# Zero products on TensorE, and a new order of a few instructions on ScalarE and VectorE, in a two-layer sequence kernel

**Trace summary.** One profiled execution on the slowest core, in us unless ns is written; L12 is line 12 of the kernel. 1 busy time (PEld: TensorE's weight loads), 2 busy tenths in 40 slices (PEclk: granted clock), 3 DMA queues, 4 the chain that ended last, 5 costly groups with the idle time before them and its releaser, 6 DMA issues.

```text
span 286.7 us, 5279 instructions
## 1 busy us (share of the span) xinstructions
PE 272.1 (95%) x1773; PEld 223.1 (78%) x1773; DVE 220.7 (77%) x471; ACT 175.2 (61%) x618; POOL 159.9 (56%) x239
## 2 busy tenths in 40 slices
PE   8699989989999998969999999999999999999993
PEld 7588878667697786754979697978878696977993
DVE  5895999898997869882799699969888774975701
ACT  2409584967628868662896688578677863540333
POOL 4967943993898765746377758666956110110112
PEclk9899999999999999995999999999999999999999
DMA  6980000002996000940059008500940493097102
GB/s 186 404 238 12 1 0 0 0 2 95 419 421 251 0 0 5 392 195 2 0 202 392 1 7 342 247 0 23 422 185 2 160 402 104 22 410 234 37 2 73
DMA packets 14874, 42.23 MB, mean 147 GB/s; under 512 B 1792, under 2 KB 9600, under 8 KB 10752
## 3 DMA queue, kind: packets, MB, share of 16 engines
q1 hardware_dynamic: 14560, 41.83, 38.7%
q10 hardware_dynamic: 288, 0.07, 0.1%
HBM read 39.53 MB, written 2.36 MB: 146 GB/s over the span
## 4 chain that ended last, share of the span: by engine, by line
PE 69%; DVE 16%; DMA 5%; ACT 5%; issue 2%; POOL 1%; SPq 1%; POOLq 0%; DVEq 0%; ACTq 0%
PE ps L644 33%; PE ps L521 6%; PE ps L617 5%; PE ps L597 5%; PE ps L606 4%; PE ps L640 4%; PE ps L630 4%; DMA first<-gates 3%; PE ps L549 3%; DMA third<-in_fwd 2%; DVE third L1616 2%; DVE second L1434 2%; PE ps L571 1%; PE ps L481 1%; DVE stats L1502 1%
## 5 line engine op out<-in xcount | busy, mean ns | idle before, releaser
L644 PE MATMUL ps<-w_out,third 128*128 128x128 f32 x704 | 89.6, 275 | 0.1
L644 PEld LDWEIGHTS ps<-w_out,third 128*128 128x128 f32 x704 | 83.9, 192 | 0.5 <-DVE third L1616 0.5
L1616 DVE TENSOR_TENSOR third<-ps,first 128x512 f32<-128x512 f32 x88 | 54.2, 682 | 2.9 <-DMA first<-gates 2.6
L876 ACT ACTIVATE first<-ps 128x512 f32<-128x512 f32 x32 | 19.1, 597 | 29.7 <-PE ps L597 16.9
L1226 POOL TENSOR_TENSOR ve<-ssq,eps 128x4 f32<-128x4 f32 x15 | 3.0, 201 | 58.9 <-ACT xy L908 58.8
L644 PE MATMUL ps<-w_out,second 128*128 128x128 f32 x192 | 26.7, 275 | 0.0
L640 PEld LDWEIGHTS ps<-w_out,first 128*128 128x128 f32 x128 | 20.5, 192 | 6.7 <-issue 6.7
L640 PE MATMUL ps<-w_out,first 128*128 128x128 f32 x128 | 24.7, 275 | 0.0
L644 PEld LDWEIGHTS ps<-w_out,second 128*128 128x128 f32 x192 | 24.0, 192 | 0.0
L1604 DVE TENSOR_TENSOR first<-ps,first 128x512 f32<-128x512 f32 x16 | 11.0, 688 | 16.6 <-PE ps L606 15.5
L521 PE MATMUL ps<-second,third 128*128 128x256 f32 x96 | 22.3, 381 | 0.8 <-issue 0.8
(11 more groups left out here) (247 smaller groups left out, 615.7 us busy)
## 6 DMA issues: line engine op xcount, KB each, us to landing
first<-gates SPq DMA_DIRECT2D x32, 1024.0 KB, 8.5
out<-xy SPq DMA_DIRECT2D x7, 256.0 KB, 3.5
xy<-in_L_attn_x SPq DMA_DIRECT2D x2, 512.0 KB, 8.0
w_out<-in_L_ffn_w SPq DMA_DIRECT2D x2, 512.0 KB
third<-in_inv SPq DMA_DIRECT2D x1, 896.0 KB, 8.9
xy<-in_L_attn_x SPq DMA_DIRECT2D x2, 384.0 KB, 8.4
third<-in_fwd SPq DMA_DIRECT2D x2, 256.0 KB, 5.2
third<-in_fwd SPq DMA_DIRECT2D x1, 384.0 KB, 7.5
```

The costliest lines, as they stand in the source:

```text
L644: last_ = mm(target[:, at], hs[(EXPERTS * n + e) % 16][:, at], w_out[l][:, 1 + e], start=False, stop=(e == EXPERTS - 1))
L876: run(sil[kind], gate_ps[:], ACT.Silu).then_inc(silu_done, 1)
L1616: tt(hs[(EXPERTS * n + e) % 16], rows[:], wbc[n % 2][:, e], MUL).then_inc(scaled, 1)
```

**Starting point.**

| what | value |
|---|---|
| median of 3 runs | 284.14 us (284.12 to 285.81) |
| span of the profiled execution | 286.7 us |
| TensorE busy | 272.1 us (95%) |
| VectorE busy | 220.7 us (77%) |
| ScalarE busy | 175.2 us (61%) |
| GpSimd busy | 159.9 us (56%) |
| chain that ended last, by engine | PE 69%, DVE 16%, DMA 5%, ACT 5% |

**Reference program.**

```
x: (4 batches, 1024 tokens, 128 channels)
y = irfft(rfft(x, 2048) * rfft(t, 2048))[:1024]      # L0: long convolution, 512 taps
x = layernorm(x + y)
x = layernorm(x + ffn(x))                            # L0
y = real(causal conv with ph^t * init + last * ph^(t+1))   # L1: a decaying complex recurrence
x = layernorm(x + y)
x = layernorm(x + ffn(x))                            # L1

ffn(x): shared = swiglu(x @ w_shared_in) @ w_shared_out
        probs  = softmax(x @ w_gate + bias);  top 2 of 8 experts keep their probability
        hid    = swiglu(x @ w1);  routed = sum_e weight[:, e] * (hid @ w2[e])
        return shared + routed
```

**Modification.** TensorE multiplies the zero tile five times more, after the filter's first two blocks. ScalarE copies the channels of both units 6 and 7 ahead of the squares of layer 1's unit 0; before, the squares stood between the two copies. The second part of batch 2's route (the choice of the second expert and the gates) stands ahead of the scaled rows of unit 3, and no longer behind the third of them. The first four instructions of half 1's forward transform stand between the spectra products of half 0; they came after all six.

```diff
@@ TensorE
             filter_block(0)
             filter_block(1)
+            keep_running(5)
             pe.wait_ge(fwd_made, 4)
             filter_block(2)
@@ ScalarE, slot(n)
-                if n in TURN_SLOT:
-                    copy_channels(1, TURN_SLOT[n][0])
+                for k in TURN_SLOT.get(n, ()):
+                    copy_channels(1, k)
                 if 0 <= n - 3 < GROUPS:
                     squares3(n - 3)
-                if n in TURN_SLOT:
-                    copy_channels(1, TURN_SLOT[n][1])
@@ VectorE, forward_transform(half, piece)
-                if piece == 0:
+                if piece == "differences":
                     have(0)
                     tt(at("d06", "d24"), low, high, SUB).then_inc(step, 1)
+                if piece == "sums":
                     tt(at("E", "D"), low, high, ADD).then_inc(step, 1)
+                if piece == "odd":
                     have(1)
                     tt(at("s15"), x[1], x[5], ADD).then_inc(step, 1)
                     tt(at("d15"), x[1], x[5], SUB).then_inc(step, 1)
+                if piece == 0:
                     own("d15")
@@ VectorE, slot(n)
                     route_first(ROUTE_SLOT[n - 1])
-                    between[2] = lambda: route_second(ROUTE_SLOT[n - 1])
+                    route_second(ROUTE_SLOT[n - 1])
@@ VectorE, the program
-            forward_transform(0, 0)
-            forward_transform(0, 1)
-            forward_transform(0, 2)
-            forward_transform(0, 3)
-            for i in range(BLOCKS):
-                multiply_spectra(0, i)
+            for piece in ("differences", "sums", "odd", 0, 1, 2, 3):
+                forward_transform(0, piece)
+            multiply_spectra(0, 0)
+            multiply_spectra(0, 1)
+            forward_transform(1, "differences")
+            multiply_spectra(0, 2)
+            forward_transform(1, "sums")
+            multiply_spectra(0, 3)
+            forward_transform(1, "odd")
+            multiply_spectra(0, 4)
+            multiply_spectra(0, 5)
             forward_transform(1, 0)
             forward_transform(1, 1)
```

**Forecast.** TensorE was taken to bound both stretches, through gaps and the clock after them: 284.1 - 2.1 (start) - 5.2 (middle) - 0 (route) = 276.8 us. It predicted 277.0 us, range 274.5 to 280.5, faster by over 1% at 0.92.

**After the run.** The edit saved 1.0% of the run time.

The changed kernel takes 281.47 us (median of 14 launches, 280.6 to 285.07), the kernel before 284.27 us (14 launches, 283.13 to 287.07). The ratio is 0.990, with an interval of 0.987 to 0.993. Over the comparisons that followed, the kernel before has a median of 284.6 us (132 launches); the changed kernel, with the 14 launches here, has 281.4 us (32 launches): 3.2 us faster, where 7.3 us were forecast.

What follows compares the result with a forecast made beforehand.

Steps and rivals of the forecast that it cites:

- 7.3 us were forecast: Whole kernel: 2.1 us at the start plus 5.2 us in the middle, taken from 284.1 us.
- 1.7 us of clock at the start: TensorE after its first gap, 10.9 to 19.8 us: five zero products keep the clock up and bring back 1.7 us.
- The middle, 5.2 us: TensorE before the logits' products: copy ahead of squares ends a 2.64 us wait and clock loss; 5.2 of 5.7 us counted.
- The 3.1 us of lowered clock: TensorE behind the middle gap until 135 us, products with w_sin onward: about 3.1 us lost, included in the 5.7.
- The start, 2.1 us: Start of the kernel: 1.7 us of TensorE clock plus perhaps 0.4 us of small waits.
- The 0.4 us for VectorE's earlier chain: VectorE, half 1's instructions between spectra products: chain moves up about 3 us, removing perhaps 0.4 us of small waits.
- The forecast's rival: Middle: gates' DMA holds it, unit 3's scaled rows are delayed, TensorE waits 2 to 3 us: 285 us; no separate chance.
- The route, 0: Batch 2's route ends earlier on VectorE, but its transpose has a fixed place on TensorE: gain 0.
- The other half of the rival: Middle: the route in front delays unit 3's scaled rows, TensorE waits 2 to 3 us for them; no separate chance.

**Why the prediction was right in direction and twice too large.**

**What made the kernel faster.** ScalarE's new order did most of it. With the two copies ahead of the squares and nothing else changed the kernel took 280.9 and 281.1 us in two comparisons, a ratio of 0.986 each time, against 281.4 us with the whole change. TensorE waited 2.3 to 2.7 us for the copy before the logits' products; with the copies first it doesn't wait. That much of the mechanism was right: the copy stood behind squares that waited for VectorE, which waited 1.2 to 1.8 us for the gates' DMA.

**The step that failed.** The forecast took a gain of 5.2 us in the middle and 1.7 us of clock at the start from one profiled execution, as if every launch had both losses. Of the 7.3 us, 4.8 were lowered clock (1.7 at the start, 3.1 in the middle) and 2.5 were waiting. The waiting came, 2.2 us of it; of the clock the medians hold about 1 us. Each launch loses its clock anew or not at all. The profiled execution had a span of 286.7 us, which is 288.7 us as launches are timed, 4.4 us above the median; three of 132 launches were as long, all at a mean clock of 0.98. The span alone stood above the median of 284.1 and above the highest of the three times, and the forecast subtracted losses of the 286.7 us from the 284.1. Between the two profiles 8.0 us did go, 2.2 at the start and 5.8 in the middle. That this is close to the sum of 7.3 is luck of the profile that was drawn; between the medians it was 3.2.

**How the 3.2 us divide.** A launch with a single fall of the clock, which costs 1.7 us, has a mean clock of 0.994 (second profile of the kernel before). Of 132 launches of the kernel before, 57 had a mean clock of 0.996 or more, with a median of 283.4 us; the other 75 had 285.3 us. Of 32 launches of the changed kernel, 27 had such a clock, with a median of 281.3 us. So, as an estimate from these medians, about 2.2 us are waiting that went in launches with a full clock too, and about 1 us is that a lowered clock has become rare.

**The middle, 5.2 us.** The gap was sized rightly, 2.3 to 2.7 us. The 3.1 us of lowered clock behind it were mis-sized: in a second profile of the kernel before, behind 2.29 us of waiting, the loss was 1.7 us (two products with w_sin took 2.07 us, the next two already 1.47), and in three other profiles with the old order (gaps of 2.39, 2.52 and 2.66 us) the clock didn't fall at all.

**The start, 2.1 us.** The forecast let the five zero products bring back 1.7 us of clock in the gap before the filter's third block, and VectorE's earlier chain 0.4 us. The clock was lowered behind gaps of 2.6 us and more (five profiles) and full behind 1.6 us and less (fifteen). The gap varies from launch to launch: the seven zero products ahead of it took 4.7 to 6.3 us, and the block behind it, with these seven alone, began at 10.3 to 11.3 us. With four in place of seven the gap was 3.87 us, the clock at 10.9 to 13.5 us was 0.52, and the kernel took 285.4 us (ratio 1.003). So the five zero products guard against a loss that part of the launches have. How large a part isn't settled: the clock fell there in 4 of 8 profiles of kernels with the seven alone, but in the two kernels that keep this start and only take the wait in the middle away (copies first, or twenty products in the gap) 5 of 24 launches had a mean clock under 0.996, against 75 of 132 of the kernel before. Beside the copies no gain of the zero products is measured: 1 of 12 launches with the copies alone had such a clock, and 5 of 32 with the whole change. The 0.4 us for VectorE's earlier chain didn't come: moved alone, its instructions changed nothing (ratio 0.999, interval 0.996 to 1.002), and TensorE was busy for 39.2 of the 40.2 us behind the start with them as without.

**Parts that don't add.** The zero products, without the copies, gave more than the start can: 282.8 us alone and 282.5 us with VectorE's changes. They hold ten more matrix instructions for TensorE, and as many weight loads. With them a packet of the instruction queue comes 5.4 to 6.1 us ahead of the spread of the gates, and no longer 4 us behind its issue; the second MB of the gates then lands in 6.3 to 6.9 us, not 8.0 to 8.4, VectorE's wait for the gates falls from 1.2 to 1.8 us to at most 0.3, and the middle gap to 0.8 to 1.0 us. Five zero products of two columns did the same (gap 1.01 us, 282.8 us, ratio 0.991, interval 0.987 to 0.995), though they too lasted 1.0 us at the start. With the copies first nothing waits for those gates in the middle, so what the zero products had gained there is gained already; hence the whole change is no faster than the copies alone. The forecast's rival, that the gates' DMA holds the middle and not the copy, was thus half right: it was the copy's place that cost, and the DMA that set how much.

**The route, 0.** Right: moved alone, 284.2 us (ratio 0.998), and the spread of the gates started where it did, 0.1 us ahead of unit 3's product with w_rin. The other half of the rival, in which the scaled rows of unit 3 come too late, didn't happen.

**Open.** Why the clock falls behind one middle gap and not behind another of the same length. Filling the gap with nine products didn't tell: no gain (ratio 1.000, 0.996 to 1.003), and a full clock in the one profile. That the instruction packet is what delays the gates rests on its place in 20 profiles, among them two pairs of launches with one and the same TensorE program; no run moved the packet by itself. Why it falls elsewhere in some launches of one program isn't known, nor is it shown that the queue is TensorE's. The late gates of unit 0, which with the clock behind them cost 3.5 us in one profile, go with such a packet too (first MB landed after 7.1 us, not 4.2 to 4.8), but were profiled only once; whether they make the launches of 284.6 us and more, 5 of 32 with the whole change, isn't shown.

**What to carry to other kernels.**

Before summing losses from a profile, compare the profiled execution's own time with the median: a launch that lies above it carries losses that the median launch hasn't, and lowered clocks are the first suspects. Price the waits of an execution apart from its clock: here the waiting came back nearly whole, and of the clock about a fifth of what the profile had shown, since only a share of the launches lose it. Two fixes that act on one wait don't add: measure each alone and one left out.

**What the runs showed of the hardware.**

- The same kernel, launched again, starts with seven products of a zero tile that take 4.7 to 6.3 us; with no other zero products behind them, a gap of 1.2 to 1.6 us followed where they took 6.1 to 6.3 us, and the clock stayed full; where they took 4.7 to 5.4 us the gap was 2.6 to 3.2 us, and it fell (8 profiles). The Trainium skill, in "TensorE: Matmul & The Clock Gate", Part 1, calls the warm-up variable from run to run; the traces agree.
- One fall of the clock in the middle cost 1.7 us (window mean 0.86) in one profile of the kernel before and 3.4 us (0.72) in another, and none in three launches whose gap was as long.
- An instruction packet of 0.02 MB that falls amid 4 MB of gates goes with a late landing of the MB in transfer: the second after 8.0 to 8.4 us instead of 6.3 to 7.0 (20 profiles), or, where the packet came early in the spread, the first after 7.1 us instead of 4.2 to 4.8 (one profile). Ten more matrix instructions and ten weight loads on TensorE at 8 us went with a packet some 10 us earlier at 115 us; in some launches of an unchanged program it was 6 us earlier by itself. An edit anywhere in an engine's program can thus act far behind it.
